# Constant matmuls in the first pair region of a two-layer graph network

### What is the reference?

```python
def _L1_gnn_ref(atomic_embedding, f_ij, pair_indices, Wg, Wi, bi, Wj, bj, Wv, bv, gate, ...):
    sp = jax.nn.softplus
    idx_i, idx_j = pair_indices[0], pair_indices[1]     # idx_i = src, idx_j = dst
    x = sp(atomic_embedding)
    g = f_ij @ Wg.T
    u = sp(x @ Wi.T + bi)
    msg = sp(x[idx_j] @ Wj.T + bj) * g
    u = u + jax.ops.segment_sum(msg, idx_i, num_segments=x.shape[0])
    ...                                                 # three residual blocks
    return gate * x + sp(u) @ Wv.T + bv
x = layernorm(x + first_layer(x, edge_index, edge_weight))
x = layernorm(x + _L1_gnn_ref(x, edge_attr_64, edge_index, ...))
```

### What was edited?

Three groups of each chunk of the first region (those after which `front` runs with g = 1, 2 and 5) get eight matmuls of two constant tiles into the bank that the readback's sums would use. They wait for nothing and signal nothing, and their result is not read.

```diff
@@ def _(pe): @@
+                    def keep_busy():
+
+                        for j in range(K):
+                            pe.matmul(back_ps[:, 0, 0:P], wts[:, WI, :], ident[:, :], start=j == 0, stop=j == K - 1)
+
                     def front(c, g, beside):
...
                             if node is not None and g == 4:
                                 beside = (multiply_u, node)
+                            if region == 0 and g in (1, 2, 5):
+                                beside = (keep_busy,)
                             nxt = following(c, g, region, groups, after)
```

### What did one profiled run look like?

One profiled execution on the slowest core, in us unless ns is written; L12 is line 12 of the kernel. 1 busy time (PEld: TensorE's weight loads), 2 busy tenths in 40 slices (PEclk: granted clock), 3 DMA queues, 4 the chain that ended last, 5 costly groups with the idle time before them and its releaser, 6 DMA issues. The chain is left out here.

```text
span 7257.2 us, 153131 instructions
## 1 busy us (share of the span) xinstructions
PE 6525.6 (90%) x40083; PEld 4773.2 (66%) x40083; DVE 5007.4 (69%) x19601; ACT 2430.7 (33%) x4587; POOL 4860.6 (67%) x4852
## 2 busy tenths in 40 slices
PE   3999999999998998889999999999999899998765
PEld 2666666666665666667777777777777777777633
DVE  8677777777776666666667676666666667666687
ACT  3565556656563222221112112111121111110154
POOL 3777777777775666667777777777777777773000
PEclk5999999999997666677889898988898889989877
DMA  5444444444443333334445444544544454545511
GB/s 174 140 131 126 136 122 136 122 136 129 128 136 113 103 103 99 102 97 135 142 140 145 129 144 144 147 140 130 143 144 141 120 152 144 148 140 189 163 57 38
DMA packets 557550, 944.47 MB, mean 130 GB/s; under 512 B 152813, under 2 KB 351722, under 8 KB 556938
## 3 DMA queue, kind: packets, MB, share of 16 engines
q1 hardware_dynamic: 378154, 574.21, 27.6%
q0 software_dynamic: 179296, 369.11, 16.1%
HBM read 576.33 MB, written 359.99 MB: 129 GB/s over the span
## 5 line engine op out<-in xcount | busy, mean ns | idle before, releaser
L1832 POOL DMA_INDIRECT sorted_rows<-p_out,p_sidx x3128 | 3186.4, 1019 | 1139.4 <-issue 917.1
L1210 POOL DMA_INDIRECT wgot<-y_parts,widx x1650 | 1594.2, 966 | 563.0 <-issue 502.9
L1292 PE MATMUL wdense_ps<-yb,wcounts 128*128 128x384 bf16 x8036 | 1652.8, 326 | 0.9 <-issue 0.9
L1440 ACT CAST wcounts<-wcounts_ps 128x686 bf16<-128x686 f32 x1476 | 1246.6, 845 | 870.3 <-PE wcounts_ps L1246 849.5
L1884 PE MATMUL p_back_ps<-p_back_hot,p_back 128*128 128x128 f32 x8000 | 1117.3, 299 | 37.6 <-DVE p_back_hot L2115 36.4
L1884 PEld LDWEIGHTS p_back_ps<-p_back_hot,p_back 128*128 128x128 f32 x8000 | 1027.5, 208 | 101.6 <-DVE p_back_hot L2115 46.2
L1292 PEld LDWEIGHTS wdense_ps<-yb,wcounts 128*128 128x128 bf16 x8036 | 786.5, 98 | 458.8 <-issue 2.4
L1868 PE MATMUL p_filt_ps<-p_wg,p_attr 64*128 64x128 f32 x6256 | 1066.8, 319 | 0.1
L1877 PE MATMUL p_values_ps<-p_window,p_hot 128*128 128x128 f32 x6256 | 1024.3, 316 | 9.8 <-ACT p_values L2265 7.8
L2080 DVE TENSOR_SCALAR p_hot<-p_ends_ps,p_wbase 128x512 f32<-128x512 f32 x782 | 585.3, 748 | 647.5 <-PE p_ends_ps L1860 622.5
L1868 PEld LDWEIGHTS p_filt_ps<-p_wg,p_attr 64*128 64x128 f32 x6256 | 896.4, 218 | 198.0 <-issue 196.2
(11 more groups left out here) (248 smaller groups left out, 6006.5 us busy)
## 6 DMA issues: line engine op xcount, KB each, us to landing
p_back<-sorted_rows SPq DMA_DIRECT2D x500, 516.0 KB
p_attr<-in_attr_t SPq DMA_DIRECT2D x782, 128.0 KB
sorted_rows<-zeros SPq DMA_DIRECT2D x39, 2515.5 KB
sorted_rows<-p_out,p_sidx POOLq DMA_INDIRECT x3128
wgot<-y_parts,widx POOLq DMA_INDIRECT x1650
p_rows<-rows_tab SPq DMA_DIRECT2D x782, 2.0 KB
y_parts<-yb SPq DMA_DIRECT2D x7, 1344.0 KB, 5.7
p_window_in<-v_tab SPq DMA_DIRECT2D x131, 64.0 KB
```

Source lines behind the costliest of these rows:

```text
L1210: pool.indirect_dma_start(out=got[:, par, t, :], out_offset=None, in_=y_parts, in_offset=bass.IndirectOffsetOnAxis(ap=idx[:, par, t:t + 1] ...
L1292: m = pe.matmul(sums_ps[:, par, 0:3 * P], counts[:, at, :], yb[:, at, :, :].rearrange("p n f -> p (n f)"), start=at == 0, stop=at == 2 * Y ...
L1440: act.copy(counts[:, half * YH:(half + 1) * YH, 2 * j * SPAN:(2 * j + 2) * SPAN].rearrange("p b (t d) -> p t b d", d=SPAN), counts_ps[:, b ...
L1832: pool.indirect_dma_start(out=sorted_rows, out_offset=bass.IndirectOffsetOnAxis(ap=sidx[:, g, k:k + 1], axis=0), in_=rows[:, g, k, :], in_ ...
```

### What were the times without the change?

| | before |
|---|---|
| median of three runs | 7249.31 us (7243.51 to 7265.85) |
| profiled execution: its time | 7259.29 us |
| profiled execution: its span | 7257.2 us |
| mean granted TensorE clock | 0.874 |
| TensorE matmul busy | 6525.6 us (90%) |
| TensorE weight load busy | 4773.2 us (66%) |
| VectorE busy | 5007.4 us (69%) |
| GpSimd busy | 4860.6 us (67%) |
| ScalarE busy | 2430.7 us (33%) |

### Faster or slower?

The edit saved 1.2% of the run time.

The changed kernel takes 7157.66 us (7151.52 to 7158.84, four runs) against 7247.77 us of the kernel before, a ratio of 0.9879 (95% interval 0.9866 to 0.9892): 90 us faster. The profiled execution took 7157.31 us with a span of 7155.2 us, and the mean granted clock rose from 0.874 to 0.911.

What follows compares the result with a forecast made beforehand. The prediction took TensorE at a low clock to bound the first region. With filler a chunk was to take 34.5 us, 2.9 us less in about 25 chunks, some 70 us, giving 7180 us, range 7130 to 7235.

Steps and rivals of the forecast that it cites:

- TensorE's clock sets the pace: First region: at a clock of 0.67 a chunk's 24.5 us of work take 36.6 us, close to the 37.4 measured.
- A chunk is 24.5 us of TensorE's own work, divided by the clock: First region: about 19.5 us for a chunk's groups plus about 5 us of node work, 36.6 us at 0.67.
- The clock rises to about 0.89, as in the later regions: First region: the granted clock rises from 0.67; at 0.89 a chunk with filler takes 35.3 us.
- A filler costs 2.3 us: First region: a filler costs as much as one readback sum, 2.3 us, so a chunk gets 6.9 us more.
- Filler closes the idle time in the fast stretches, and so the clock rises: First region: TensorE waits in fast stretches; filler closes that idle time, as the readback does later, where 0.89 is granted.
- GpSimd's own pace, 32.0 us a chunk, is the floor: First region: a chunk's 24 scatters on GpSimd allow no less than the later regions' 32.0 us.
- The later regions and the end stay: Behind the first region nothing changes; the gain is 2.9 us in about 25 chunks, some 70 us.
- The way to the other side: First region: clock stays near 0.75 as TensorE waits for VectorE's masks; chunk 41.9 us, kernel near 7360 us; slower: chance 0.11.

### Why was the prediction right?

The prediction was 7180 us, range 7130 to 7235; measured were 7157.66 us. The main cause of the gain: the filler raises TensorE's granted clock in the first region from 0.67 to 0.92 (2400 to 3200 us), and the chunk goes from 37.2 to 33.0 us although TensorE has 24 matmuls more to do in it. That window also takes in some shorter chunks without node work; with node work alone it is 37.1 and 33.4 us, and these 3.7 us in 24 chunks are 89 of the 93 us by which the readback starts earlier. That the gain was forecast so closely is in part luck, as two terms of the sum were off and a third was left out.

- "TensorE's clock sets the pace": right. With sixteen matmuls in each filler instead of eight the clock was 0.95 and the chunk 37.6 us; with four it was 0.87 and 31.8 us. With eight one-row matmuls the clock was 0.58 and the chunk 47.1 us. With short waits in the filler's place, about 1 us a chunk, clock (0.66) and time (7247.38 us) stayed as before the change.
- "A chunk is 24.5 us of TensorE's own work, divided by the clock": the work was set too high, and TensorE's idle time was put at nothing. Busy time of a chunk times the clock, both from the window of 800 us, gives an estimate of the work at full clock: 32.8 us x 0.67 = 22.0 us before the change, and with the filler taken off 22.2 us with it, 22.1 with four matmuls a filler, 21.7 with sixteen. A plain group took 3.1 us at full clock, so six take 18.6 us, and the node work is about 3.4 us and not the 5 us estimated. In its place stands the idle time: 4.4 us a chunk before the change, 2.7 with it, 3.2 with four matmuls a filler, 2.8 with sixteen. The two errors nearly cancel, which is why the bare division, work by clock, comes within 1% for fillers of four, eight and sixteen matmuls (31.5, 32.8 and 37.8 us against 31.8, 33.0 and 37.6 in that window). That is luck. Where TensorE was long at half clock the division asks too much: 39.7 us against 38.7 with all filler in one group, 52 against 47.1 with one-row fillers.
- "The clock rises to about 0.89, as in the later regions": right; 0.92 in that window, 0.90 from 2300 to 3160 us.
- "A filler costs 2.3 us": this term was mis-sized. That was the mean busy time of readback sums over fast and slow stretches, and so had a part of the low clock in it already, which the division by the clock then counted again. At full clock the changed kernel's filler is busy for 2.05 us and holds the next operation up by 1.89. Three of them are 5.7 us and not 6.9; 30.2 / 0.92 gives 32.8 us a chunk (measured 33.0) where 34.5 was forecast. This is most of the 20 us or so by which the prediction was too high; the rest is the clock, 0.92 where 0.89 was named.
- "Filler closes the idle time in the fast stretches, and so the clock rises": the reason was wrong in the main. The short pauses went and the idle time of a chunk fell from 4.4 to 2.7 us. But what replaced two or three waits for VectorE's masks of 1.5 to 1.8 us in a chunk (53 in 800 us) is one of 2.8 us (22 in 800 us), while VectorE normalises nodes, and the clock falls behind it too. And with four matmuls in each filler TensorE had 64 such waits, 77.2 us of them against 85.7 before the change, and yet a clock of 0.87. Idle time doesn't decide the clock: it was 3.2 us a chunk both with four matmuls a filler, at 0.87, and with all 24 in one group, at 0.76, and least, 1.8 us, with one-row fillers, at 0.58. What was missed is the way back to full clock: a low stretch that lasted 17 us before the change lasted 6.4 us with it. With all 24 matmuls in one group the pause was the same 2.83 us, the low stretch 16 us, and the kernel slower than before the change, 7282.26 us. And with fillers of the same number and place, but of one row, TensorE was busy for 769 of 800 us, the clock fell to half without a pause ahead, and the kernel took 7507.25 us.
- "GpSimd's own pace, 32.0 us a chunk, is the floor": wrong, without effect on the time forecast. Behind the node work the changed kernel placed 32 scatters in the 40 us from 3120 us on, which is 30 us a chunk; and with four matmuls a filler, at 31.8 us a chunk, GpSimd still waited for finished rows for 47.9 of 800 us. The later regions' pace isn't a bound that GpSimd sets for the first.
- "The later regions and the end stay": right within 0.3%, 2348 scatters in 3120 us against 2342.
- The way to the other side, a clock that stays near 0.75: it did not come with this change, but such a clock came with the filler in one group (0.76). The price named for it, 41.9 us a chunk and 7360 us, was too high: 38.7 us and 7282.26 us were measured.

The change gives away some of what it could bring. Before it the kernel took 7247.77 us, with it 7157.66. With four matmuls in each filler instead of eight the kernel took 7129.75 us, 28 us less, with an interval of the ratio (0.9815 to 0.9849) below that of the change (0.9866 to 0.9892). Which part of the pattern the clock answers to, beyond rows, amount and place, is open.

### What carries over to other kernels?

Where TensorE at half clock is the limit, look at the granted clock beside the busy time, as both may be high or low on their own. To price a change, divide the work at full clock by the clock and add the idle time that is left; take the work from a stretch at full clock. Filler matmuls can pay on such a stretch: here they did with all 128 rows and spread over three groups of six, one of them right behind the long pause, and did not with one row or all in one group. As little as brings the clock back is best: from eight to sixteen matmuls a filler the chunk grew by 4.5 us.

### What did the runs show of the hardware that was not expected?

- A busy TensorE lost its full clock without a pause, in the middle of a filler of one-row matmuls, and stayed at half for the 36.6 us that followed, busy for 34.81 of them.
- Behind pauses of 2.8 us the clock fell to half with every full-size filler. In the kernel before it fell behind shorter ones; these are waits of 1.48 and 1.79 us for VectorE's masks, and the look-up behind them at half clock:

```profile
2903.39 0.34 PE L1846 MATMUL p_rank_ps<-p_ranks,p_last 128*128 128x400 f16 x1 [1.48 <-DVE p_bucket_hot L2069]
...
2913.10 0.34 PE L1846 MATMUL p_rank_ps<-p_ranks,p_last 128*128 128x400 f16 x1 [1.79 <-DVE p_bucket_hot L2069]
...
2914.90 2.07 PE L1877 MATMUL p_values_ps<-p_window,p_hot 128*128 128x128 f32 x8
```

- The clock didn't come back by itself while TensorE worked through the group's own matmuls almost without idle time: 17 us in the kernel before (busy for 15.55), 16 us with the filler in one group. With eight matmuls in each of three groups it was back after 6 us. With four it was so in some places and not in others: 6 us at 2928 us, 13.7 us at 2569 us.
- The gain in clock is far from linear in the filler: 0.67, 0.87, 0.92 and 0.95 for none, four, eight and sixteen matmuls in each of the three groups.
